# A compressed-interaction tower: another cover of the field triples, and eight fields looked up by one-hot matrices

## The diff under test

The fields are reordered, so that the eight with tables of 1,000 rows come first, and the groups become 8, 6 and 12 fields (before 9, 6 and 11). The two sets of pairs have 123 and 75 rows with blocks of 27 and 18 columns (before 121 and 87 with 27 and 16), and `pairs`, `blocks` and `feats` are laid out with the field index innermost. Products of two fields are made by diagonals of triangles and by rectangles over all 32 groups at once, instead of one instruction per first field and half. `pairs` and `blocks` are no longer split in halves; the two sets of pairs have their own semaphores, and the fills of set 1 come first. All `blocks` are written by ACT. `z` takes 34 products (31 for the second layer) instead of 35. The sums are moved by other DMAs: eight once the fills of set 1 are drained, four once all fills are, and one after two of those four have landed. Eight fields instead of three are made from one-hot matrices for the last five tiles, and are not gathered there; DVE makes their one-hot matrices between the groups of rows of tiles 0 to 2. PE runs `hidden2` after the first 14 products of `z`, not ahead of them.

```diff
+ORDER = (0, 3, 7, 8, 11, 12, 17, 23, 2, 9, 13, 16, 18, 20, 24, 1, 4, 5, 6, 10, 14, 15, 19, 21, 22, 25)
...
+SS, MS, BS = M0, B0 - M0, FIELDS - B0
+SH, MH, BH = SS // 2, MS // 2, BS // 2
+MB = MS + BS
+GROUPS = (range(0, M0), range(M0, B0), range(B0, B0 + BH), range(B0 + BH, FIELDS))
+LATE = range(1, len(GROUPS))
+HOT = range(0, M0)
 HOT0 = 3
...
-GATHERED = [[f for f in fs if f not in HOT] for fs in GROUPS]
...
+BB_RECT = BB_TRI + 2 * triangle(BH)
+ONE_S = BB_RECT + BH * BH
+SM = MS
+MM_TRI = SM + SS * MS
+MM_RECT = MM_TRI + 2 * triangle(MH)
+ROWS = (ONE_S + SS, MM_RECT + MH * MH)
+COLS = (1 + FIELDS, MB)
+COL0 = (0, 1 + M0)
+W_P2 = ONE_S
+W_XB = W_P2 + ROWS[1]
+US = W_XB + B0 * BS
+CROSS = (SS + MS) * MB
+CROSS_S = SS - 1
+CROSS_ROWS = (CROSS_S * MB, (1 + MS) * MB)
...
+FILLS = [(1, r0, min(7, R - r0)) for r0 in range(0, R, 7)] + [(0, r0, 4) for r0 in range(0, R, 4)]
+P2_FILLS = sum(c for c, _, _ in FILLS)
...
             def pack(units, moved):
...
+                half = U_P2M + MH
+                sp.dma_start(units[SM + MIDS:SM + 2 * MIDS, U_P2M:half, :],
+                             units[SM:SM + MIDS, half:half + MH, :]).then_inc(moved, 16)
+                for d in range(REST_DEEP):
+                    at = U_P2B + d * REST_UNITS
+                    sp.dma_start(units[d * REST:(d + 1) * REST, REST_UNIT:REST_UNIT + REST_UNITS, :],
+                                 units[SM:HOSTED, at:at + REST_UNITS, :]).then_inc(moved, 16)
+            def host(units, moved, lo, hi, at):
+                sp.dma_start(units[lo:hi, U_B:U_B + BS, :],
+                             units[at:at + hi - lo, U_P2B:U_P2B + BS, :]).then_inc(moved, 16)
...
             def move_sums(g, t):
...
+                sp.wait_ge(bank_drained, fill(g, t, P2_FILLS))
+                pack(sums, packed_moved)
+                sp.dma_start(sums[MB:CROSS_ROWS[1], CROSS_UNIT + 1, :],
+                             sums[0:MS, U_P2M:U_P2M + MB, :]).then_inc(cross_m_moved, 16)
                 sp.wait_ge(bank_drained, fill(g, t + 1, 0))
...
+                sp.dma_start(sums[0:CROSS_ROWS[0], CROSS_UNIT, :],
+                             sums[ONE_S:ONE_S + CROSS_S, U_M:U_M + MB, :]).then_inc(cross_s_moved, 16)
+                sp.dma_start(sums[0:MB, CROSS_UNIT + 1, :],
+                             sums[ONE_S + CROSS_S:ROWS[0], U_M:U_M + MB, :]).then_inc(cross_s_moved, 16)
+                host(sums, hosted_moved, *HOST_RECT)
+                host(sums, hosted_moved, *HOST_SPARE)
+                sp.wait_ge(cross_s_moved, (g * 2 + (t + 1)) * (16 * 2))
+                host(sums, hosted_moved, *HOST_ONES)
...
             def gather(g, t, late=False):
...
                 pool.sem_inc(gather_started, 1)
-                for n, fs in enumerate(GROUPS):
+                for n in LATE if late else range(len(GROUPS)):
                     done = (late_gathered if late else gathered)[t % 2][n]
-                    for f in GATHERED[n] if late else fs:
+                    for f in GROUPS[n]:
                         pool.indirect_dma_start(
                             rows[t % 2][:, f * K:(f + 1) * K], None, tables[f],
                             bass.IndirectOffsetOnAxis(ap=idx[t % 2][:, f:f + 1], axis=0),
...
                 for c in range(HOT_CHUNKS):
-                    last = dve.tensor_scalar(one_hot[0:size, c, :], hot_idx[0:size, i, :], row_sb[0:size, c:c + 1],
+                    last = dve.tensor_scalar(one_hot_of(i)[0:size, c, :], hot_idx(i)[0:size, :], row_sb[0:size, c:c + 1],
                                              None, ALU.is_equal)
...
+            def triangles(to, row, f0, halves, n):
+                for d, at in bands(n):
+                    places = to[:, :, row:row + halves * triangle(n)].rearrange("p r (k w) -> p r k w", w=triangle(n))
+                    upper = feats_ps[:, f0:f0 + halves * n, :].rearrange("p (k i) r -> p r k i", i=n)
+                    lower = feats[:, :, f0:f0 + halves * n].rearrange("p r (k i) -> p r k i", i=n)
+                    last = dve.tensor_tensor(places[:, :, :, at:at + n - d], upper[:, :, :, 0:n - d], lower[:, :, :, d:n],
+                                             ALU.mult)
+                return last
+            def rectangle(to, row, a, na, b, nb):
+                shape = [P, R, na, nb]
                 return dve.tensor_tensor(
...
+                    feats_ps[:, b:b + nb, :].rearrange("p (o b) r -> p r o b", o=1).broadcast_to(shape),
+                    feats[:, :, a:a + na].rearrange("p r (a o) -> p r a o", o=1).broadcast_to(shape), ALU.mult)
...
+            def rows_of_s():
+                ones_by(pairs[0], ONE_S, 0, SS)
+                triangles(pairs[0], SS_TRI, 0, 2, SH)
+                rectangle(pairs[0], SS_RECT, 0, SH, SH, SH)
+            def rows_of_m():
+                ones_by(pairs[1], 0, M0, MS)
+                rectangle(pairs[1], SM, 0, SS, M0, MS)
+                triangles(pairs[1], MM_TRI, M0, 2, MH)
+                rectangle(pairs[1], MM_RECT, M0, MH, M0 + MH, MH).then_inc(pairs_made[1], 1)
...
+            def feats_free(g, t):
+                dve.wait_ge(pairs_made[0], g * 2 + t)
+                dve.wait_ge(blocks_made, g * 2 + t)
+            def pairs_free(g, t, c):
+                dve.wait_ge(bank_filled, fill(g, t, 0) if c == 0 else fill(g, t - 1, P2_FILLS))
...
+            def early_s(t):
+                if t:
+                    feats_free(0, t)
+                transpose(0, t, 0)
+                if t:
+                    pairs_free(0, t, 0)
+                feats_there(0, t, 0)
+                rows_of_s()
...
+            def late_tile(g, t):
+                feats_free(g, t)
+                hot = hot_feats[:, :, bass.ds(g * (2 * R) + (t - HOT0) * R, R)]
+                dve.tensor_copy(feats[:, :, 0:SS].rearrange("p r f -> p f r"), hot)
+                dve.tensor_copy(feats_ps[:, 0:SS, :], hot).then_inc(feats_made[0], 1)
+                for n in LATE:
+                    transpose(g, t, n, late=True)
+                pairs_free(g, t, 1)
+                feats_there(g, t, 1)
+                rows_of_m()
+                pairs_free(g, t, 0)
+                feats_there(g, t, 3)
+                rows_of_s()
+                triangles(pairs[0], BB_TRI, B0, 2, BH)
+                rectangle(pairs[0], BB_RECT, B0, BH, B0 + BH, BH).then_inc(pairs_made[0], 1)
...
+            make_one_hot(1)
+            early_b(0)
+            make_one_hot(2)
+            early_s(1)
+            make_one_hot(3)
+            early_m(1)
+            make_one_hot(4)
+            early_b(1)
+            make_one_hot(5)
+            dve.wait_ge(dense_kept, len(DENSE_PARTS))
+            add_dense(0, 0)
+            make_one_hot(6)
+            early_s(2)
+            early_m(2)
+            make_one_hot(7)
+            early_b(2)
+            add_dense(0, 1)
+            dve.wait_ge(hot_kept, len(HOT_GROUPS))
...
             def sums_fill(g, t, k):
...
-                pe.wait_ge(bank_drained, fill(g, t, k - 2))
+                c, r0, n = FILLS[k]
+                if k == 0:
+                    pe.wait_ge(blocks_made, g * 2 + (t + 1))
+                    pe.wait_ge(pairs_made[1], g * 2 + (t + 1))
+                if k == P2_FILLS:
+                    pe.wait_ge(pairs_made[0], g * 2 + (t + 1))
+                if k >= len(RING):
+                    pe.wait_ge(bank_drained, fill(g, t, k - 2))
...
+                for r in range(r0, r0 + n):
                     last = pe.matmul(banks[0:ROWS[c], RING[k % 3], (r - r0) * width:(r - r0 + 1) * width],
...
+                                     pairs[c][:, r, :], blocks[:, r, :, COL0[c]:COL0[c] + COLS[c]],
                                      start=True, stop=True)
                 last.then_inc(bank_filled, 1)
...
+            def z2_first(g, t):
                 pe.wait_ge(bank_drained, fill(g, t + 1, 0))
...
+                z2(Z2_FIRST)
+            def z2_packed(g, t):
+                pe.wait_ge(packed_moved, (g * 2 + (t + 1)) * (16 * PACK_DMAS))
+                z2(Z2_PACKED)
+            def z2_last(g, t):
+                pe.wait_ge(hosted_moved, (g * 2 + (t + 1)) * (16 * HOST_DMAS))
+                return z2(Z2_LAST)
+            def z1(g, t, z1_ps):
+                pe.wait_ge(cross_s_moved, (g * 2 + (t + 1)) * (16 * 2))
+                pe.wait_ge(cross_m_moved, (g * 2 + (t + 1)) * 16)
...
+            def tile(g, t, hot_groups=0, hot_after=None):
                 for k in range(len(FILLS)):
                     sums_fill(g, t, k)
-                    if k == 2:
+                    if k == P2_FILLS - 1:
+                        if hot_groups:
+                            pe.wait_ge(hot_kept, hot_groups)
                         hidden1(g, t - 1)
+                z2_first(g, t)
                 hidden2(g, t - 1)
-                z(g, t)
+                if hot_after is not None:
+                    hot(hot_after)
+                z2_packed(g, t)
                 output(g, t - 1)
-                z_rest(g, t)
```

(160 more changed lines are left out.)

597 lines of the change are left out of this document (275 added, 322 removed).

## What the kernel has to compute

```python
e = jnp.stack([tbl_0[ids[:, 0]], ..., tbl_25[ids[:, 25]]], axis=1)      # (1024, 26, 32)
x1 = jnp.einsum('bik,bjk,hij->bhk', e, e, W1) + b1[None, :, None]       # W1 (128, 26, 26)
x2 = jnp.einsum('bik,bjk,hij->bhk', x1, e, W2) + b2[None, :, None]      # W2 (128, 128, 26)
z = jnp.sum(jnp.concatenate([x1, x2], axis=1), axis=-1)                 # (1024, 256)
h = jnp.concatenate([z, dense_ctx], axis=1)                             # (1024, 272)
h = jnp.maximum(h @ W_top1 + b_top1, 0.0)                               # 512
h = jnp.maximum(h @ W_top2 + b_top2, 0.0)                               # 256
y = h @ W_top3                                                          # (1024, 1)
```

## Baseline

| | |
|---|---|
| time, median of 3 runs | 288.0 us (287.9 to 291.54) |
| span of the profiled execution | 287.1 us |
| PE busy | 249.1 us (87%) |
| DVE busy | 195.2 us (68%) |
| ACT busy | 141.2 us (49%) |
| POOL busy | 186.8 us (65%) |
| one-hot products on PE (L755), three fields | 7.1 us |
| longest waits of PE: fills for pairs from DVE, 4 times | 15.0 us |
| longest waits of PE: `z` for packed sums by DMA, 7 times | 6.8 us |
| fills of tile 0 begin | 46.0 us |

### Profiler output for the unedited kernel

The page is one execution under the profiler, slowest core; times in us unless marked ns, Lnnn a source line. Parts: engine busy times, 40 slices in busy tenths (PEclk is TensorE's granted clock), DMA queues, the critical chain, the costliest instruction groups (busy, mean ns, idle before and its releaser), DMA issues.

```text
span 287.1 us, 6274 instructions
## 1 busy us (share of the span) xinstructions
PE 249.1 (87%) x2233; PEld 230.1 (80%) x2233; DVE 195.2 (68%) x932; ACT 141.2 (49%) x264; POOL 186.8 (65%) x200
## 2 busy tenths in 40 slices
PE   1999765997899849998499989988998499999996
PEld 0465455997899839997499989987998499999996
DVE  3899859965994579609974799469808976694001
ACT  0777797474344442538135825563437235825402
POOL 6777777777777777777777777777777777300000
PEclk9999995999999986999779999999999689999999
DMA  5950011111101110111100210111011001100000
GB/s 142 356 174 12 14 17 35 21 32 35 17 13 30 34 18 14 17 31 33 16 14 16 45 23 15 26 38 16 14 29 33 14 14 14 43 3 0 18 21 3
DMA packets 13405, 10.45 MB, mean 36 GB/s; under 512 B 5370, under 2 KB 11955, under 8 KB 13381
## 3 DMA queue, kind: packets, MB, share of 16 engines
q1 hardware_dynamic: 7205, 6.97, 8.4%
q0 software_dynamic: 6176, 3.17, 7.1%
HBM read 7.84 MB, written 0.00 MB: 27 GB/s over the span
## 4 chain that ended last, share of the span: by engine, by line
POOL 54%; issue 18%; PE 17%; DMA 4%; DVE 3%; SPq 2%; ACT 0%; POOLq 0%
POOL rows L405 54%; PE banks L683 9%; PE banks L692 4%; DMA rows<-in_tbl,idx 2%; DVE pairs L488 2%; SPq L356 2%; DMA sums<-sums 1%; DVE blocks L504 1%; PE banks L718 1%; PE banks L726 1%; PE banks L719 1%; DMA idx<-in_ids 1%; PE banks L828 1%; PE banks L733 0%; PE banks L820 0%
## 5 line engine op out<-in xcount | busy, mean ns | idle before, releaser
L405 POOL DMA_INDIRECT rows<-in_tbl,idx x193 | 185.2, 960 | 59.6 <-issue 58.5
L683 PE MATMUL banks<-blocks,pairs 128*87 128x64 f32 (+1 forms) x1024 | 107.1, 270 | 20.8 <-DVE pairs L488 15.0
L683 PEld LDWEIGHTS banks<-blocks,pairs 128*87 128x87 f32 (+1 forms) x1024 | 105.4, 186 | 22.4 <-issue 22.2
L488 DVE TENSOR_TENSOR pairs<-banks,feats 128x176 f32<-128x176 f32 (+10 forms) x512 | 98.7, 314 | 2.0 <-PE banks L683 1.4
L874 ACT ACTIVATE sums<-banks 121x432 f32<-121x432 f32 (+1 forms) x96 | 52.0, 550 | 61.0 <-PE banks L683 61.0
L692 PE MATMUL banks<-sums,wr_mem 121*128 121x128 f32 (+3 forms) x560 | 66.2, 276 | 6.8 <-DMA sums<-sums 6.8
L692 PEld LDWEIGHTS banks<-sums,wr_mem 121*128 121x128 f32 (+3 forms) x560 | 63.8, 192 | 9.0 <-DMA sums<-sums 8.4
L856 ACT ACTIVATE blocks<-feats 32x272 f32<-32x272 f32 (+2 forms) x68 | 47.9, 704 | 13.5 <-DVE banks L480 12.6
L479 DVE STREAM_TRANSPOSE feats<-rows 128x352 f32<-128x352 f32 (+4 forms) x32 | 12.0, 374 | 52.6 <-DMA rows<-in_tbl,idx 52.6
L504 DVE COPY blocks<-banks 32x80 f32<-32x80 f32 (+1 forms) x112 | 31.8, 284 | 1.6
L670 PE MATMUL banks<-s,wr_mem 128*128 128x361 f32 x52 | 16.2, 473 | 0.0
(11 more groups left out here) (62 smaller groups left out, 147.3 us busy)
## 6 DMA issues: line engine op xcount, KB each, us to landing
rows<-in_tbl,idx POOLq DMA_INDIRECT x193, 2.4
wr_mem<-in_w_t SPq DMA_DIRECT2D x2, 832.0 KB, 7.7
hot_idx<-in_hot_ids SPq DMA_DIRECT2D x3, 320.0 KB, 8.4
sums<-sums SPq DMA_DIRECT2D x8, 102.5 KB
wt_z<-in_wt SPq DMA_DIRECT2D x1, 512.0 KB, 8.9
wt_sb<-in_wt SPq DMA_DIRECT2D x1, 512.0 KB, 10.4
cross<-sums SPq DMA_DIRECT2D x8, 49.5 KB
hot_table<-in_tbl SPq DMA_DIRECT2D x3, 125.0 KB
```

The costliest lines, as they stand in the source:

```text
L405: pool.indirect_dma_start(rows[t % 2][:, f * K:(f + 1) * K], None, tables[f], bass.IndirectOffsetOnAxis(ap=idx[t % 2][:, f:f + 1], axis=0) ...
L488: return dve.tensor_tensor(pairs[h][:, :, row:row + n].rearrange("p r w -> p w r"), feats_ps[:, bs, rs], feats[:, a:a + 1, rs].broadcast_t ...
L683: last = pe.matmul(banks[0:ROWS[c], RING[k % 3], (r - r0) * width:(r - r0 + 1) * width], pairs[h][:, r % RH, at_row:at_row + ROWS[c]], blo ...
```

## Timing with the edit

Run time went down by 2.9%.

The changed kernel takes 281.74 us (median of 4 runs, 280.97 to 282.0) against 289.77 us of the kernel before in the same session (4 runs, 287.9 to 292.92). The ratio is 0.9714, with a 95% interval of 0.9639 to 0.979: about 2.9% faster. The spans of the two profiled executions are 287.1 and 279.8 us, so 7.3 us are to be found.

What follows compares the result with a forecast made beforehand. The prediction took POOL's gathers to bound the kernel before, and PE tiles 3 to 7 after the change. 288 us, less 16 saved there, plus 8 lost ahead of tile 2, gave 280 us, range 269 to 292.

Steps and rivals of the forecast that it cites:

- The main cause: Tiles 3 to 7: gathers pace the kernel at 29.2 us a tile; dropping 25, 18 a tile or 22.8 us, makes PE the limit.
- PE's time per late tile: Tiles 3 to 7: about 25.6 us of PE work, 26.2 us a tile with 0.6 us put on top.
- its own work per tile hardly moves: PE in late tiles: one product fewer in z, eight columns more in the fills, so still about 25.6 us.
- the drain: End of each late tile: last drain, no longer covered by hidden2, and chained DMAs of the sums add 0.6 us.
- Tiles 3 to 7: Five late tiles at 26.2 us instead of 29.35, so 16 us saved.
- The loss ahead of tile 2: Before tile 2: its fills begin near 116 us instead of 108.27, so 8 us lost.
- The cause that was named: Ahead of tile 2: five more one-hot fields add 22.5 us on DVE and 12 us of PE, part hidden.
- The rival: Late tiles: ACT's copies stay at the old rate, PE waits some 4 us a tile; about 298 us, slower chance 0.10.
- DVE's products: Products of fields on DVE: cheaper, in fewer and longer instructions than 314 ns x 512.

## Looking back

### Why the prediction was right, and where two of its terms were wrong

**The main cause.** The kernel before was paced by the gathers, and the change takes five of 23 away from each of the last five tiles. That is what makes it faster. With those gathers put back and nothing else, the changed kernel has a span of 297.8 us instead of 279.8. With as many taken from the old kernel and nothing else, the span is 272.2 instead of 287.1 us. The prediction said this from two numbers that agree, 23 x 1.27 = 29.2 us for POOL and 29.35 us from tile to tile, and both runs bear it out. The rest of the change brought no gain of its own: the new kernel without the work of the five added one-hot fields took 272.9 us, and the old one with as few gathers 272.2.

PE was busy 87% (its weight loads 80%) and POOL 65% before. The Trainium skill's page "Perfetto Trace Analysis", section "Identifying the Most-Contended Engine", has the engine with the highest occupancy optimized first, and judges TensorE by the busy share of its weight loads. By either share this would have been PE, and here the measurement decides against it: the gathers alone gave 14.9 us, while the new cover with its shorter PE tile and with all 23 gathers was 1.8% slower than before. The pace from tile to tile, held against each engine's own period (for POOL the idle 0.30 us ahead of each gather included), told what the share of busy time did not.

**PE's time per late tile** was forecast as hardly moved: 25.6 us of work, and 26.2 with new waits. The 25.6 was right for the old work (25.7 measured once the gathers were out of the way), but the new tile takes 24.0 us. The failed step is "its own work per tile hardly moves". The groups of the second layer's products, before and after:

```profile
L692 PE MATMUL banks<-sums,wr_mem 121*128 121x128 f32 (+3 forms) x560 | 66.2, 276 | 6.8 <-DMA sums<-sums 6.8
```

```profile
L738 PE MATMUL banks<-sums,wr_mem 115*128 115x128 f32 (+3 forms) x496 | 63.6, 286 | 9.1 <-DMA sums<-sums 4.8
```

The 560 instructions of before are two for each product, so 35 a tile, and three more products are for the first layer. The 496 of after are 31 a tile, and again three more. So 38 fell to 34, by four and not by one: the prediction, and the text on the change, set the 34 against a 35 without the first layer. At 0.23 us each that is 0.9 us. The fills of a late tile, before and after:

```profile
169.37 3.06 PE L683 MATMUL banks<-blocks,pairs 128*121 128x108 f32 x32
...
174.11 8.98 PE L683 MATMUL banks<-blocks,pairs 128*121 128x108 f32 x96
```

```profile
176.30 4.48 PE L730 MATMUL banks<-blocks,pairs 128*75 128x72 f32 x64
...
182.45 7.03 PE L730 MATMUL banks<-blocks,pairs 128*123 128x108 f32 x64
```

They took 3.06 + 8.98 = 12.04 us a tile and now take 4.48 + 7.03 = 11.51, although their moving side grew from 172 to 180 columns per group of rows. What shrank is the stationary side, from 121 + 87 to 123 + 75 columns. The Trainium skill's page "TensorE: Matmul & The Clock Gate", section "LDWEIGHTS (loading the stationary operand)", gives the time of a weight load as about its columns / 1.2, in ns. An estimate from that page: 10 columns less in each of 64 pairs of loads are 0.53 us a tile. The trace agrees, with 12.04 - 11.51 = 0.53 us; no run changed the columns alone. The wait for packed sums (0.8 us a tile) is gone, and the drain costs 0.6, as forecast. Together that is 0.9 + 0.5 + 0.8 - 0.6 = 1.6 us, of the 1.7 between 25.7 and 24.0. Tiles 3 to 7 gained 26.7 us, where 16 were forecast.

**The loss ahead of tile 2** was forecast as 8 us, for the work of five more one-hot fields, and is 20.0 us. The cause that was named is real and costs somewhat less: with that work left out the kernel is 6.9 us faster. The failed step is that nothing was put down for what changed ahead of tile 0, where 15.8 of the 20.0 us arise (first fills at 61.8 instead of 46.0 us), 10.0 of them by the order of DVE's program. DVE stood 9.4 us for the first gathered rows while the first one-hot matrix could have been made (it ran at 10.8 us once that was tried), did 3.9 us of rows of fields between the folds, and through a chain kept ACT from draining the transposed weights, for which PE waited 5.1 us. With only the order of that stretch changed the span fell by 9.2 us, to 270.6, and the ratio to before from 0.9714 to 0.9293. If the two parts add up, 3 to 4 of the 20.0 us remain, and they have no run of their own; PE's waits of 4.8 us in tile 0 for DMAs of the sums (1.7 before) are the nearest candidate.

**Two errors offset, by luck.** 10.7 us too little gain in the tiles and 12.0 us too little loss ahead of them left 280 us against 281.74 measured, so the closeness of the total owes something to chance.

**The rival.** The prediction's way to a slower kernel was that ACT's copies stay at the old rate and PE waits 4 us a tile for the unhalved `blocks`. The copies took 910 ns for 832 elements, where 272 took 703: 1.1 ns per element instead of 2.6. PE waited for them 0.3 us in all, so the rival did not come. The same holds for DVE's products, 1743 ns for 1,536 elements against 447 ns for 176. Where the rows came late, with the gathers put back, PE did wait for ACT's copies, up to 4.6 us a tile. No run shows that the unhalved blocks were the reason. From the end of a tile's last gather to its first fill 6.0 to 6.9 us passed in tiles 4 to 7 there, and 8.1 and 8.3 us in tiles 3 and 6 of the kernel before, where PE waited 4.0 us too.

### What to carry to other kernels

- Before you shorten the work of the busiest engine, compare the period of the loop with the period of each engine's own work. Two that agree to half a per cent (29.2 and 29.35 us here) point to the limit, and a wait for another engine may only be that limit handed on.
- When a change moves work into a start-up phase, the order of each in-order program there matters as much as the amount: an early wait in DVE's program held two other engines, and reordering alone was worth more (9.2 us) than dropping all the added work (6.9 us).
- A stream that paces the kernel keeps every delay to its end: look for lengthened or late transfers in the first tiles too. With the five gathers put back, 11.5 us of early delay were still there at the last gather.

### What the runs showed of the hardware that had not been expected

A gather on POOL takes 0.94 us, but in the changed kernel one took 5.63, and only 12 were under way between 40 and 60 us where 17 were before. It began at the end of DVE's folds, which add two operands in SBUF, and ended after the comparisons of the second one-hot matrix, SBUF to SBUF. In four kernels (the changed one, gathers put back, the cover alone, no more one-hot work) it took 5.63 or 5.64 us. With the last rows of tile 0 made ahead of the second one-hot matrix, so that a transpose followed the folds, the gather at that place took 1.94. POOL of the changed kernel, then of the swapped one, in order of time:

```profile
41.56 1.44 POOL L383 DMA_INDIRECT rows<-in_tbl,idx  x1 [0.30 <-issue]
43.31 5.63 POOL L383 DMA_INDIRECT rows<-in_tbl,idx  x1 [0.30 <-issue]
49.24 0.94 POOL L383 DMA_INDIRECT rows<-in_tbl,idx  x1 [0.30 <-issue]
```

```profile
42.04 1.44 POOL L383 DMA_INDIRECT rows<-in_tbl,idx  x1 [0.30 <-issue]
43.78 1.94 POOL L383 DMA_INDIRECT rows<-in_tbl,idx  x1 [0.30 <-issue]
```

The Trainium skill's page "SBUF — State Buffer", section "Who interferes with whom", says that DVE and GpSimd share a port pair, that DVE's two-port modes hold it for a whole instruction, and that a DVE instruction with two inputs in SBUF contends with a GpSimd instruction that reads SBUF. These rows fit that in kind. That the port is the cause was not tried by itself: equal one-hot matrices made elsewhere lengthened their gathers mostly to 1.1 us and at most to 2.01. What made this one so long is open; it is the only one that lay across the end of the long run of folds and the comparisons behind it.

The granted clock was 0.72 on the mean in the 17.2 us between the first transpose of the changed kernel and its fills, after PE had stood for 11.4 us, and 0.65 in the same stretch (14.6 us) of the kernel with DVE's program ahead of tile 0 reordered, where PE had stood for 3.6; in the kernel before it was 0.93, after 2.1 us. So part of the new order's longer transposes is the lower of the two clocks, and the shorter wait did not bring the higher one back. In the late tiles of the changed kernel, where PE never stands for more than 0.6 us, the granted clock was 1.00. In the kernel before, the waits of 4.58, 4.00 and 3.98 us ahead of tiles 2, 3 and 6 were each followed by first fills of 5.2 to 5.9 us that else took 3.06.
